# Four places in place of two for the parts of keys and queries on their way to the stacks

### What does this kernel compute?

```python
q = (x @ Wq + bq).reshape(b, n, H, HD)
k = (x @ Wk + bk).reshape(b, n, H, HD)
v = (x @ Wv + bv).reshape(b, n, H, HD)
scores = jnp.einsum('bnhd,bmhd->bhnm', q, k) * scale
scores = jnp.where(mask, jnp.float32(-jnp.inf), scores)
attn = jax.nn.softmax(scores, axis=-1)
h = jnp.einsum('bhnm,bmhd->bnhd', attn, v).reshape(b, n, d)
y = h @ Wo + bo + x
...
return (y - mu) * jax.lax.rsqrt(var + EPS) * gamma + beta
```

### Which lines change?

In the eight-head layers `part_high` and `part_low` get four places of 128 x 512 each in place of two, one for every block of a group of heads. Block n goes to place n mod 4, and a move reads the two places of its halves. The wait for a free place looks back two moves in place of one. In the first batch the query blocks had been put into the buffers of the probabilities; now they go to the parts as all others do. The size of the dynamic DMA scratch is set to 2048, which leaves room for the larger buffers.

```diff
+PART_SLOTS = 2 * HALVES
...
-        part_high, part_low = (m.sb(f"part_{s}", [P, 2, BANK], F32R) for s in ("high", "low"))
+        part_high, part_low = (m.sb(f"part_{s}", [P, PART_SLOTS, BANK], F32R) for s in ("high", "low"))
...
-        def block_parts(n):
-
-            if n >= HALF or BLOCKS[n % HALF][0] == "k":
-                return part_high, part_low
-            return tuple(probs[:, i, :].bitcast(F32R).rearrange("p (n c) -> p n c", c=BANK) for i in range(2))
...
-                    p_high, p_low = block_parts(n)
-                    stack, parts = ((k_stack, (p_high, p_low, p_high)) if which == "k" else
-                                    (q_stack, (p_high, p_high, p_low)))
+                    stack, parts = ((k_stack, (part_high, part_low, part_high)) if which == "k" else
+                                    (q_stack, (part_high, part_high, part_low)))
+                    first = (n - 1) % PART_SLOTS
...
-                                         part[j * HEAD_DIM:(j + 1) * HEAD_DIM].rearrange(
+                                         part[j * HEAD_DIM:(j + 1) * HEAD_DIM, first:first + HALVES].rearrange(
...
-                    return block_parts(n)[0 if highs else 1][:, n % 2, :], bank[:]
+                    return (part_high if highs else part_low)[:, n % PART_SLOTS, :], bank[:]
...
             def block_slots_free(eng, n):
-                if n >= HALF:
-
-                    eng.wait_ge(s_moved, 16 * MOVES * (n // 2))
+                if n >= PART_SLOTS:
+
+                    eng.wait_ge(s_moved, 16 * MOVES * ((n - PART_SLOTS) // HALVES + 1))
...
-    nc = bacc.Bacc("TRN2", target_bir_lowering=False, num_devices=1)
+    nc = bacc.Bacc("TRN2", target_bir_lowering=False, num_devices=1, dynamic_dma_scratch_size=2048)
```

### Where does the old version spend its time?

The page is one execution under the profiler, slowest core; times in us unless marked ns, Lnnn a source line. Parts: engine busy times, 40 slices in busy tenths (PEclk is TensorE's granted clock), DMA queues, the critical chain, the costliest instruction groups (busy, mean ns, idle before and its releaser), DMA issues. The chain is left out here.

```text
span 4218.6 us, 100826 instructions
## 1 busy us (share of the span) xinstructions
PE 3879.4 (92%) x39024; PEld 3373.8 (80%) x39024; DVE 3088.3 (73%) x6318; ACT 2740.1 (65%) x5174; POOL 1534.0 (36%) x1251
## 2 busy tenths in 40 slices
PE   4999999999997798969999999996899999999998
PEld 3787887888886688859889898995788888888886
DVE  3887887887875676636666666664678888888887
ACT  3998998998995222223333333332789988888887
POOL 3334234234220121136666666664132133133121
PEclk9999999999998899989999999997999999999999
DMA  4323323323321111123333333333333343333330
GB/s 115 85 69 99 96 69 99 97 69 99 89 59 47 45 41 41 43 98 102 92 100 97 92 100 88 102 92 106 74 94 100 78 104 92 83 93 93 79 84 27
DMA packets 193548, 351.18 MB, mean 83 GB/s; under 512 B 29872, under 2 KB 135088, under 8 KB 193072
## 3 DMA queue, kind: packets, MB, share of 16 engines
q1 hardware_dynamic: 193072, 344.71, 29.7%
HBM read 202.00 MB, written 41.94 MB: 58 GB/s over the span
## 5 line engine op out<-in xcount | busy, mean ns | idle before, releaser
L787 DVE CUSTOM_DVE_ANT_0 l_probs<-l_scores,l_penalty 128x1024 f32<-128x1024 f32 x1024 | 1240.5, 1218 | 93.4 <-PE l_scores L621 49.9
L933 ACT ACTIVATE l_probs<-l_probs,l_row_min 128x1024 f32<-128x1024 f32 x1024 | 1189.5, 1162 | 61.8 <-DVE l_row_min L787 58.1
L642 PE MATMUL l_turned<-l_ident,l_probs 128*128 128x128 f32 x8192 | 1091.9, 276 | 79.7 <-ACT l_probs_t L758 76.9
L642 PEld LDWEIGHTS l_turned<-l_ident,l_probs 128*128 128x128 f32 x8192 | 926.0, 141 | 255.9 <-issue 130.0
L758 ACT COPY l_probs_t<-l_turned 128x512 f32<-128x512 f32 x1536 | 852.4, 592 | 59.2 <-PE l_turned L642 56.7
L621 PE MATMUL l_scores<-l_k_stack,l_q_stack 96*128 96x512 f32 x2048 | 702.5, 431 | 41.9 <-DMA l_q_stack<-l_probs 22.4
L1420 POOL TENSOR_SCALAR l_penalty<-l_adj 128x1024 f32<-128x1024 int32 x128 | 467.4, 3652 | 287.6 <-DVE l_row_min L1589 279.8
L661 PE MATMUL l_summed<-l_probs_t,l_values 128*32 128x128 f32 x16384 | 500.3, 274 | 1.5 <-ACT l_probs_t L758 1.5
L758 DVE COPY l_probs_t<-l_turned 128x512 f32<-128x512 f32 x512 | 352.1, 688 | 171.4 <-PE l_turned L642 168.8
L1550 ACT ACTIVATE l_probs<-l_probs,l_row_min 128x1024 f32<-128x1024 f32 x128 | 147.4, 1151 | 496.8 <-DVE l_row_min L1589 496.8
L661 PEld LDWEIGHTS l_summed<-l_probs_t,l_values 128*32 128x32 f32 x16384 | 431.6, 110 | 44.4 <-issue 42.5
(11 more groups left out here) (209 smaller groups left out, 7822.3 us busy)
## 6 DMA issues: line engine op xcount, KB each, us to landing
l_penalty<-adj SPq DMA_DIRECT2D x128, 512.0 KB, 3.6
l_adj<-adj SPq DMA_DIRECT2D x128, 512.0 KB, 3.8
l_k_stack<-l_part_high SPq DMA_DIRECT2D x256, 128.0 KB, 2.4
l_q_stack<-l_part_high SPq DMA_DIRECT2D x240, 128.0 KB, 2.4
l_k_stack<-l_part_low SPq DMA_DIRECT2D x128, 128.0 KB, 2.4
l_x_in<-after SPq DMA_DIRECT2D x16, 1024.0 KB, 6.7
after<-l_result SPq DMA_DIRECT2D x128, 128.0 KB, 3.8
l_q_stack<-l_part_low SPq DMA_DIRECT2D x120, 128.0 KB, 2.4
```

What stands on the lines that cost most here:

```text
L642: op = nc.tensor.transpose(turned[half % 2][:, j * P:(j + 1) * P], probs[:, item % RING, k * P:(k + 1) * P], ident[:])
L787: nc.vector.tensor_tensor_reduce(out=probs[:, item % RING, :], in0=scores[item % 2][:], in1=penalty[:, tile, :], scale=1.0, scalar=3.0e38, ...
L933: nc.scalar.activation(probs[:, item % RING, :], probs[:, item % RING, :], ACT.Exp, bias=row_min[:, head:head + 1], scale=-1.0, accum_out= ...
```

### What were the times without the change?

| what | value |
|---|---|
| median of 3 runs | 4227.01 us |
| profiled execution, own time | 4220.46 us |
| its span | 4218.6 us |
| TensorE busy (matmul) | 3879.4 us, 92% |
| VectorE busy | 3088.3 us, 73% |
| ScalarE busy | 2740.1 us, 65% |
| GpSimd busy | 1534.0 us, 36% |
| granted TensorE clock, mean | 0.972 |
| transfers to the stacks: from issue to landing, median | 2.4 us |
| line 543 (the moves) on the chain that ended last | SyncE 2%, transfer to `k_stack` 1% of the span |

### Did it help?

Faster: a run takes 1.5% less time than it did.

The changed kernel takes 4161.98 us (median of 4 runs, 4160.71 to 4163.10) against 4227.52 us (4 runs, 4220.86 to 4228.27): a ratio of 0.985, 95% interval 0.9838 to 0.9862, or 65.5 us less. The profiled execution took 4161.74 us, 58.7 us less than the profiled one of before, which is at the low end of its spread.

What follows compares the result with a forecast made beforehand. TensorE, working 92% of the span in the eight-head layers, was taken as the bound; 30 holds at 1.6 us give 48 us, less a few for shifted waits, so 4180 us, between 4152 and 4205.

Steps and rivals of the forecast that it cites:

- 30 holds of ScalarE go: First query block's rounding in each head group: 30 waits for key transfers, 74.9 us, vanish, leaving about 0.7 us product waits.
- TensorE gets 1.6 us back for each: Eight-head layers: each of ScalarE's 30 removed holds returns 1.6 us to TensorE, 48 us; ceiling 76.9 us of copy waits.
- a few: Deduction from the 48 us on TensorE: a few us for waits that merely shift.
- The mis-sized term: The 1.6 us price per hold, citing one case where 2.31 us on ScalarE became 1.30 + 0.25 us on TensorE.
- ScalarE is the engine that matters: Eight-head layers: holding ScalarE beyond TensorE's lead of two or three items idles TensorE; ScalarE's 30 waits are 2.5 us each.
- the scores are not fed later: Query moves to the scores: they end no later than before and are needed several units on, so no loss.
- a smaller scratch for transfers could make it slower: Key transfers: if SyncE had one under way, 24 take 58 us per head group; some 3 us lost 32 times, about 4320 us.

### Why was the prediction right?

The prediction was that the reuse of the two places holds ScalarE, that the hold reaches TensorE, and that four places take it away, for 4180 us, between 4152 and 4205. Measured were 4161.98 us. The main cause is shown: the wait of the query blocks' parts for the key transfers. With that wait put back alone, and everything else of the change kept, the kernel took 4222.4 us, beside 4223.3 us for the kernel before in the same runs.

- **That 30 holds of ScalarE go, 74.9 us, and become an ordinary wait for the product.** Right: the idle time before the rounding that a transfer ended is 0 in the changed kernel, and the wait for the products rose only from 63.8 us (92 times) to 74.1 us (115 times).
- **That TensorE gets 1.6 us back for each, 48 us.** Its idle time in the two layers fell by 47.6 us, 1.59 us per hold. The gross term was larger, 57.4 us less waiting for ScalarE's copies, and 9.0 us came back as waits of the scores for the row minimum, where the forecast took off "a few". That the net is 1.6 us per hold once more is in part luck: the price came from one hold, the gross was 1.9 us, and the shift took the difference.
- **The mis-sized term: the step counted idle time only.** It took the price from one hold with gaps of 1.30 and 0.25 us, after which TensorE's clock stayed up. After other gaps (2.07 us in one) the granted clock fell to 0.52, and eight turns took 1.91 us in place of 1.04. Eight such stretches are in the layers of the kernel before and none in those of the changed one, and TensorE's busy time for the same matmuls there fell by 9.8 us. With the idle time that makes 57.4 us in the two layers (the same figure as the wait above by chance), 1.9 us per hold, in the profiled executions. How much of the 9.8 us the clock took is not shown: with VectorE alone held, the last layer had no half-clock stretch and still 3.5 us more busy time than in the changed kernel. The Trainium skill (TensorE: Matmul & The Clock Gate, Terms) prices throttled time at the time spent so, times the part of the clock that is missing; by that, eight stretches of 3.4 us at half clock would be an estimated 13.6 us, beside the 9.8 us by which the busy time fell.
- **The rest, 65.5 less 58.7 us**, is the spread of the kernel before: 19 of its runs lie between 4213.9 and 4229.6 us, and the profiled one is a short one. The shortest of the nineteen ran at a mean granted clock of 0.974 and the three longest at 0.970, which fits half-clock stretches as a cause of the spread but does not show it.
- **That ScalarE is the engine that matters.** Too narrow: the forecast priced ScalarE's hold alone and left out VectorE, which waits for the same landing. With VectorE alone held until the transfers landed, the kernel took 4190.2 us, and TensorE waited 23.7 us for the copies that VectorE makes; with ScalarE alone held, 4196.1 us. Either hold costs about half of the gain, and whether they add up or overlap stays open.
- **That the scores are not fed later.** Right: the scores waited for a query transfer only at the two starts, 22.4 us before and 21.6 us after.
- **That a smaller scratch for transfers could make it slower, some 4320 us.** It did not: with the scratch alone changed the kernel took 4219.8 us beside 4223.3 us, and the issues kept their 592 ns.

### What carries over to other kernels?

Where an engine works through one list in order, a wait for a free buffer is not a matter of the instruction that waits: all that stands behind it waits too, and if the scarce engine is fed from that list, most of the wait can come out there (here 74.9 us of ScalarE's waits, with VectorE held behind them, were 57.4 us of time in the two layers; with ScalarE alone held, 45.8 us of waits made the kernel 34.1 us longer than the changed one). Look in the profile for a wait on a transfer that only frees a place, and give the place a second set where memory allows. When such a gap is priced, count the gap and also what TensorE's clock does after it.

### What did the runs show of the hardware?

Short gaps of a TensorE that was otherwise busy were followed by stretches of about 3.4 us in which the granted clock was about half (0.52, the 1.2 GHz level), and eight turns took up to 1.94 us in place of 1.04. In the trace of the kernel before, the two layers have eleven gaps of 1.8 us and longer. Seven were followed by such a stretch, among them all five over 2 us; four, of 1.82 to 1.89 us, were not. The eighth stretch followed two gaps of 1.27 and 1.29 us. With the scratch alone made smaller, two gaps of 2.12 and 2.08 us were followed by none. So the length of one gap did not settle it, and what did is not shown here. TensorE's busy time in the two layers was 9.8 us longer than in the changed kernel, which has no such stretch there; how much of this the clock took is open.

The changed kernel's runs also lie closer together, 4160.7 to 4163.1 us, than those of the kernel before, 4220.9 to 4228.3 us (4 runs each).
